# A four-layer graph network on one core: 35 adjacency parts and 32 gathered groups in place of 38 and 26

### What does this kernel compute?

```python
def _gcn_conv(x, src, dst, norm, W, b, n_nodes):         # block L0, twice, relu after each
    xw = x @ W
    msg = xw[src] * norm[:, None]
    return jax.ops.segment_sum(msg, dst, num_segments=n_nodes) + b

def _sage_conv(h, src, dst, Wl, bl, Wr, num_nodes):       # block L1, twice, relu between
    agg = _mean_aggr(h, src, dst, num_nodes)              # segment_sum(h[src], dst) / degree
    return agg @ Wl.T + bl + h @ Wr.T

x = _layernorm(x + _L0_gnn_ref(...))    # two gcn layers
x = _layernorm(x + _L1_gnn_ref(...))    # two sage layers
x = _layernorm(x + _L2_gnn_ref(...))    # weighted edges
x = _layernorm(x + _L3_gnn_ref(...))    # edge features, batch norms
```

### Which lines change?

One line: the number of dense parts goes from 38 to 35, and the first gathered group from 78 to 72, of 104. What follows from it by the kernel's own formulas: dense parts cover 35 x 125 = 4,375 targets; 32 groups are gathered in each round in place of 26; a gathered unit comes after 1.08 parts on average in place of 1.45; 875 tiles are built in place of 950; and the chunks whose product is made while the round runs (NEARLY = (NODE0 - 128) // 896) are 4 of 7 in place of 5.

```diff
-    NBLK, GFIRST = 38, 78
+    NBLK, GFIRST = 35, 72
     NODE0 = NBLK * BW
     NGATH = NG - GFIRST
     NTILE = NBLK * VW
```

### What does the profiler show before the change?

One profiled execution on the slowest core, in us unless ns is written; L12 is line 12 of the kernel. 1 busy time (PEld: TensorE's weight loads), 2 busy tenths in 40 slices (PEclk: granted clock), 3 DMA queues, 4 the chain that ended last, 5 costly groups with the idle time before them and its releaser, 6 DMA issues. The chain is left out here.

```text
span 4942.7 us, 63682 instructions
## 1 busy us (share of the span) xinstructions
PE 3193.3 (65%) x23462; PEld 2903.4 (59%) x23462; DVE 1606.5 (33%) x4664; ACT 1175.7 (24%) x1927; POOL 2614.3 (53%) x2640
## 2 busy tenths in 40 slices
PE   1588876885887688443333333355878777777777
PEld 1477765784877587443323323244777777766776
DVE  5588841222223232331212112144222222222224
ACT  4344430001000000122222222233222222222224
POOL 2554425655555655366666666624555555555550
PEclk8699987996998899665666566566676677777776
DMA  3344434664566466311111111112111111111111
GB/s 115 124 158 149 156 130 153 213 223 135 181 213 209 143 205 199 109 33 34 34 34 34 34 34 35 33 28 62 34 34 34 34 34 34 34 33 34 34 33 28
DMA packets 177090, 445.94 MB, mean 90 GB/s; under 512 B 68901, under 2 KB 115386, under 8 KB 156946
## 3 DMA queue, kind: packets, MB, share of 16 engines
q1 hardware_dynamic: 93332, 293.68, 16.4%
q0 software_dynamic: 83456, 148.23, 13.9%
HBM read 350.21 MB, written 91.50 MB: 89 GB/s over the span
## 5 line engine op out<-in xcount | busy, mean ns | idle before, releaser
L1216 PE MATMUL ps<-arena 128*125 128x288 bf16 x7448 | 1177.2, 301 | 175.8 <-issue 124.4
L736 POOL DMA_INDIRECT work_all<-parts_dram,idx_all x832 | 849.6, 1021 | 714.4 <-PE ps L1141 412.7
L1703 POOL DMA_INDIRECT arena<-table,idx_all x832 | 789.5, 949 | 797.0 <-DVE arena L1812 444.4
L1216 PEld LDWEIGHTS ps<-arena 128*125 128x125 bf16 x7448 | 995.8, 146 | 251.2 <-issue 169.7
L1302 POOL DMA_INDIRECT arena<-table,idx_all x832 | 825.0, 992 | 422.6 <-issue 243.3
L553 DVE TENSOR_TENSOR aggX<-aggX,ps 96x128 f32 x208 | 59.0, 284 | 1196.6 <-remote 740.9
L1451 PE MATMUL ps<-arena 128*96 128x128 f32 x1664 | 327.6, 355 | 151.8 <-issue 150.6
L1873 PE MATMUL ps<-M,arena 96*128 96x96 f32 x1664 | 399.7, 338 | 23.4 <-issue 18.9
L1451 PEld LDWEIGHTS ps<-arena 128*96 128x96 f32 x1664 | 284.9, 228 | 163.9 <-issue 162.9
L1443 PE MATMUL ps<-arena,w 96*96 96x128 bf16 x832 | 95.7, 284 | 401.4 <-ACT arena L1331 299.4
L1092 PE MATMUL ps<-arena,spare 128*128 128x245 bf16 x950 | 290.4, 312 | 98.3 <-ACT arena L785 38.2
(11 more groups left out here) (341 smaller groups left out, 4737.5 us busy)
## 6 DMA issues: line engine op xcount, KB each, us to landing
arena<-blocks_dram SPq DMA_DIRECT2D x114, 1568.0 KB
blocks_dram<-arena SPq DMA_DIRECT2D x38, 1568.0 KB
arena<-table,idx_all POOLq DMA_INDIRECT x1664
parts_dram<-arena SPq DMA_DIRECT2D x28, 504.0 KB, 3.1
work_all<-parts_dram,idx_all POOLq DMA_INDIRECT x832
arena<-qtable SPq DMA_DIRECT2D x104, 72.0 KB
ea_dram<-arena SPq DMA_DIRECT2D x1, 4992.0 KB, 13.2
arena<-ea_dram SPq DMA_DIRECT2D x1, 4992.0 KB
```

The lines of the kernel that those rows point to most:

```text
L736: eng.indirect_dma_start(out=gat_rows[kk % 3][:, u, :], out_offset=None, in_=parts_dram[:, :], in_offset=bass.IndirectOffsetOnAxis(ap=idx_ ...
L1216: last = nc.tensor.matmul(apply_ps[n % 2][0:w, :], blk[m % 3][:, b, 0:w], Hs[:, b, :], start=b == 0, stop=b == NB - 1)
L1703: eng.indirect_dma_start(out=rows[g % NROW][:, u, :], out_offset=None, in_=table[:, :], in_offset=bass.IndirectOffsetOnAxis(ap=idx_all[:, ...
```

### How long did it take before?

| | |
|---|---|
| time, median of 3 runs | 4934.73 us (4919.32 to 4937.36) |
| profiled execution, its own time | 4944.4 us |
| span in its profile | 4942.7 us |
| TensorE matmul busy | 3193.3 us, 65% |
| TensorE weight load busy | 2903.4 us, 59% |
| VectorE busy | 1606.5 us, 33% |
| ScalarE busy | 1175.7 us, 24% |
| GpSimd busy | 2614.3 us, 53% |
| data moved | 445.94 MB |

### Faster or slower?

The kernel now needs 1.7% more time.

| | before | after |
|---|---|---|
| time, median | 4937.57 us (4918.29 to 4950.46, 10 runs) | 5015.3 us (5006.56 to 5045.76, 9 runs) |
| ratio to before, 95% interval | | 1.0171 (1.0146 to 1.0195) |
| profiled execution, its own time | 4944.4 us | 5027.65 us |
| span in its profile | 4942.7 us | 5025.9 us |
| round 1, from its first gather to the next round's | 587.4 us | 584.2 us |

The change made the kernel 1.7% slower. The last five lines are stretches of the two traces: all of the difference lies in rounds 2 to 4 (+36.6, +31.1 and +18.1 us), round 1 gained 3.2 us, and the edge passes did not move.

What follows compares the result with a forecast made beforehand. The prediction took round 1 as bound by building parts, and gathers as setting the pace in rounds 2 to 4 wherever TensorE runs undisturbed. Its terms, -21 - 15 + 7 = -29 us, gave 4906 us, range 4865 to 4960 us.

Steps and rivals of the forecast that it cites:

- round 1 gains 21 us: Round 1, bound by building parts: three parts fewer remove about 33 us, six more groups add about 2 us each.
- each of rounds 2 to 4 gains 5 us: Rounds 2 to 4: less TensorE work, limited by GpSimd's gathers, gives 5 us a round, 15 us in all.
- 11 us less of TensorE's work: Rounds 2 to 4: a round loses 18.6 us of TensorE time by parts and gains 7.2 by groups.
- GpSimd waits for TensorE for 413 us, so more gathers fit: Four rounds: GpSimd waits 413 us; 32 groups need about 335 us and fit a round of some 370 us, tightly.
- the prediction's price for six groups: Groups cost about 2 us each in round 1, about 1.2 us of TensorE later, and 10 to 10.4 us of GpSimd.
- at 1075 us TensorE stood idle for 6.4 us because of a gather: At 1075 us gathers already set the pace, leaving TensorE idle for 6.4 us.
- one chunk more behind each round loses 7 us: Behind each round, one more chunk's VectorE steps make 6 us, exposed mainly after round 4: 7 us lost.
- The sum: Whole kernel: -21 - 15 + 7 = -29 us, giving 4906 us.
- The rival: Rounds 2 to 4: six groups' 62 us find 40 us slack, each lengthens 22 us; about 4987 us; chance of slower 0.18.

### Why was the prediction wrong?

**The main cause.** The change adds 192 indirect DMAs in the four rounds, and they hold TensorE up; in the main it is not GpSimd's time that is short. Added to the kernel before, 208 indirect DMAs of 8 bytes a row cost 288 us (1.0571 times); nearly as much of GpSimd's time spent on memsets in the same place (244 in place of 265 us) made it 130 us faster (0.9735 times); 228 small plain DMAs from another queue cost nothing (0.9996 times). In the changed kernel itself, taking 192 DMAs out again, with all its units left and stale rows in the place of those not fetched, gave 0.9689 times the kernel before in place of 1.0171, a difference of 238 us; short pauses between the groups of DMAs (memsets on GpSimd) gave 1.0083.

**How it shows.** While GpSimd issues indirect DMAs one after another, the signal of TensorE's last matmul comes late and the next matmuls come one by one. In round 2 of the changed kernel the second part's matmuls are recorded by 762.75 us, its sum starts at 796.71, 4.9 us after a run of indirect DMAs has ended; with nearly no gathers (32 in a round) the same sum starts 4 us after the last indirect DMA of the round, and from there matmuls follow each other at 6.2 us a part. Waits of VectorE's sums for such late signals rose from 404 to 522 us with the change, and fell to 247 us with the memsets on the kernel before. TensorE's waits for these sums, before the small matmuls that carry them on, rose from 42 to 146 us with the change; with the pauses 71 us were left, with the 192 DMAs out 107. These waits show the delay and don't measure it: with the 208 small DMAs added they stayed at 42 us and the late signals rose to 456 only, while the gaps between the parts' matmuls that end by no releaser rose from 124 to 236 us (in the changed kernel they fell to 49).

**Predicted: round 1 gains 21 us.** It gained 3.2. That three parts are worth some 33 us there and six groups cost about 12 was reckoned from matmuls, sums and one-hots. Both terms were off. In the traces six groups more alone made round 1 16 us longer, and leaving three parts out of that kernel took 19.5 us off (the kernel before differed by 1.2% beside the two, some 7 us of this round). What the reckoning left out is that a group's eight indirect DMAs cost round 1 too, although GpSimd is not its limit: with as few of them as before, round 1 of the changed kernel takes 523.5 us in place of 584.2.

**Predicted: each of rounds 2 to 4 gains 5 us.** They lost 36.6, 31.1 and 18.1 us. The count behind it (11 us less of TensorE's work) was right as far as it went, but TensorE got through its work more slowly: in the stretch of gathers of round 2 it did 2017 matmuls in 404.67 us after, 2018 in 358.15 us before. Of these 46.5 us, 10.5 are busy time, at a mean granted clock of 0.85 in place of 0.87, and 36 are idle time, so a lower clock is the smaller part.

**Predicted: GpSimd waits for TensorE for 413 us, so more gathers fit.** This is the step that failed first. These waits were read as slack that new DMAs would fill. By the runs they are no such slack: memsets may fill them (81 us were left, and the kernel was faster), indirect DMAs may not (383 us were left, and the kernel was 288 us slower). So the prediction's price for six groups, TensorE's matmuls and the part of GpSimd's issuing time that does not fit, had no term for what the DMAs do to TensorE.

**Predicted: at 1075 us TensorE stood idle for 6.4 us because of a gather.** It waited for VectorE's sum of a part whose matmuls were recorded as done by 1067.8 us. That sum began at 1074.90, by a signal 7 us late, 1.7 us after a run of eight indirect DMAs had ended. The releaser was named in the row (a sum on VectorE) and was not followed on to what the sum waited for.

**Predicted: one chunk more behind each round loses 7 us.** No such loss is in the traces: from the last unit of a round to the next stage's first gather rounds 2, 3 and 4 took 37.6, 31.7 and 31.6 us before, and 39.3, 30.2 and 24.2 us after.

**The sum.** Six groups more alone measured 1.0374 times before, +185 us, where the prediction's terms for them come to 12 us in round 1 and 7 to 14 us in each later round, some 50 us. The three parts, with the later chunk, are worth 100 us by the difference of the two ratios, where it had 33 + 3 x 18.6 - 7 = 82. So the parts were sized about right in total, and the groups at about a quarter of their cost.

**The rival.** The prediction's slower case (4987 us) had the right direction and 28 us too little, by GpSimd running out of time; that it came near the measured 5015 us is in part luck, as it had round 1 gain 21 us and left out what the DMAs do to TensorE. The pauses tell against that as the main cause: they add to GpSimd's time and take time off. It has a share all the same: with the pauses only 77 us of GpSimd's waits for TensorE and 40 us of late signals are left in four rounds, and rounds 2 to 4 gain 6 to 12 us each by them, where round 1, with more room on GpSimd, gains 17 us.

**What stays open.** By which path an indirect DMA holds TensorE up is not settled. Bytes are not it (with rows of 8 bytes a DMA cost 1.4 us, with full rows, by the 192 taken out, 1.2), nor GpSimd being busy, nor small packets and landings of plain DMAs. That the pause works by letting TensorE catch up is read from the timelines, not tried by itself. The price is no constant either: all but 96 of the 832 gathers taken out of the kernel before saved 312 us, 0.42 us each. And with as many indirect DMAs as the kernel before the changed kernel is some 150 us faster than it, more than the 100 us of the parts; whether its shorter runs of six or seven DMAs are the reason was not tried. Nor was it tried whether TensorE's own instructions come late: the profile shows two queues that load instructions (299 packets in the changed kernel), but not when.

The Trainium skill says of DMAs from GpSimd that their descriptors are computed by software on it, while hardware makes those of DMAs from SyncE ("DMA: Bandwidth & Descriptors", section "SWDGE vs HWDGE vs iDMA"). The traces agree: an indirect DMA keeps GpSimd busy for about 0.94 us, while the 228 plain ones added on SyncE's queue left GpSimd's time for its gathers where it was (847.0 us with them, 849.6 without). The Trainium skill also says that engines and DMAs reach SBUF by separate sides, so that "A DMA cannot be slowed by a compute op, and vice versa", that TensorE never waits on anyone there, and that an apparent slowdown is one of descriptors which GpSimd can't write while VectorE holds their shared port ("SBUF — State Buffer", section "SBUF: two separate sides"). The plain DMAs here agree with it (0.9996). Indirect DMAs do slow TensorE here (1.0571, with its matmuls one by one while they run); as no run shows that this happens at SBUF, the two need not contradict each other, but separate sides there are no ground for pricing such DMAs at nothing.

### What carries over to other kernels?

Before filling an engine's waits with more of its work, ask what kind of work it is: here GpSimd's idle time took memsets for less than nothing, and indirect DMAs for 1.4 us each. A price for an indirect DMA is best measured by adding a few tiny ones, and an equal time of something else beside it; the two together tell a busy engine from a disturbed neighbour. It holds for a few more or less: taking nearly all of them away gave back 0.42 us each. Where a row names an engine as releaser, follow it one step further, and look at "remote" waits (the profile finds no sender near) on a signal that only one engine sends: here they showed that TensorE's records ran up to 34 us ahead of its signals. The edge passes of this kernel, which issue 1,664 indirect DMAs, have such waits too (740.9 us in front of one line of VectorE in the kernel before); pauses were not tried there.

### What did the runs show of the hardware that was not expected?

- Indirect DMAs slow TensorE by far more than its waits for their landing: +288 us for 208 DMAs of 8 bytes a row, with 11 us more of such waits; nothing for 228 plain DMAs with such rows.
- A kernel became faster by useless work: nine memsets of 0.21 us behind each run of eight indirect DMAs took 2.65% off, four on the changed kernel 0.9%.
- The recorded end of a matmul can be far ahead of its signal: 34 us at the start of round 2, both before (part recorded by 765.5 us, sum at 799.61) and after (762.75 and 796.71).
